# Lead, round pauses and expert order of a fused adaLN block: norms moved to ScalarE, gates and weight splits reordered on GpSimd

### What is the reference?

```python
mod = (silu(c) @ wmod).reshape(2, 6, 1, 128)
sa, ca, ga, sb, cb, gb = (mod[:, i] for i in range(6))
ga = (2 * (ga >= 0) - 1) * maximum(abs(ga), 0.25)      # gb likewise
h = layernorm(x) * (1 + ca) + sa
x = x + ga * attention(h)          # softmax(q k^T / sqrt(8)) v, then w_out
h = layernorm(x) * (1 + cb) + sb
x = x + gb * experts(h)            # top 2 of 8, three layers each, relu between
```

### What was edited?

1. The layer norm's application for the two late groups of the lead (`ln_norm(x_sb, 2, 0)` and `3`) goes from VectorE to ScalarE (`normal_rows`), with a bias `-mean * rstd` that GpSimd makes. TensorE's transposes of those groups, projections and `gate_rows` of the lead are put in another order, and the dummy matmuls go to another bank and are three fewer.
2. GpSimd's `residual_gates` runs before the first round's split instead of after the first round's shift.
3. `AHEAD` is 16 instead of 18.
4. The transpose of the maxima of round u+2 comes two slots after the end of round u's attends, once the accumulator is copied out; ScalarE copies the accumulator at once and the maxima two slots later.
5. In the tail, `spread_sums(0)`, `spread_sums(1)` and `project_out(0)` come some slots later each; `spread_sums(GB)` comes ahead of `gate_transposes(0)`.
6. In the expert stage from visit 5 on, GpSimd splits the weights of visit v before it scales the third layer of visit v-1.
7. The last group is copied, transposed, added and stored in two halves, the second store from ScalarE's queue.

```diff
     STEPS = ROUNDS * KT
-    AHEAD = 18
+    AHEAD = 16
     PARTS = 3
...
         minus_half = sb("minus_half", [P, NT])
+        mean_rstd = sb("mean_rstd", [P, GB * GT])
         xn = sb("xn", [P, 2, GT, E])
...
         win_in, wmod_in, c_in, bias_in, late_in = (sem(s) for s in ("win_in", "wmod_in", "c_in", "bias_in", "late_in"))
-        consts, stacks_set, gates_raw = (
-            sem(s) for s in ("consts", "stacks_set", "gates_raw"))
+        consts, stacks_set, gates_raw, shift_rdy = (
+            sem(s) for s in ("consts", "stacks_set", "gates_raw", "shift_rdy"))
         exp_c, silu_rdy, mod_mm, mod_rdy, gates_rdy, wout_rdy, xg_rdy = (
...
+        def half_tiles(n):
+
+            at = (G - 1) * GT + n * GT // 2
+            return slice(at, at + GT // 2)
+
+        def last_cols(n):
+
+            at = (G - 1) * W + n * W // 2
+            return slice(at, at + W // 2)
+
...
                     next_weights(v + 3)
-            for g in range(G):
+            for g in range(G - 1):
                 sp.wait_ge(out_rdy, g + 1)
                 sp.dma_start(out_t[:, tiles(g), :], y_out[:, tiles(g), :]).then_inc(out_done, 16)
-            sp.wait_ge(out_done, 16 * G)
+            sp.wait_ge(out_rdy, G)
+            sp.dma_start(out_t[:, half_tiles(0), :], y_out[:, half_tiles(0), :]).then_inc(out_done, 16)
+            sp.wait_ge(out_done, 16 * (G + 1))
...
                 rstd_of(g, 0)
+            link(nc.gpsimd.tensor_scalar(mean_rstd[:, :], mv[:, GB * GT:, 0], -1.0, None, ALU.mult))
+            pool.wait_ge(ln_rstd, G)
+            nc.gpsimd.tensor_tensor(mean_rstd[:, :], mean_rstd[:, :], rstd[:, GB * GT:], ALU.mult).then_inc(shift_rdy, 1)
             nc.gpsimd.memset(VS[:, :, :, D:D + 1], 1.0).then_inc(stacks_set, 1)
...
+            residual_gates()
             for u in range(ROUNDS):
...
                 shift_rows(u)
-                if u == 0:
-                    residual_gates()
                 if u == 1:
...
             rstd_of(GB + 1, G)
-            scale_last(4)
-            weights(5)
-            split_rows(GB)
-            weights(6)
-            split_rows(GB + 1)
-            for v in range(7, VISITS):
-                weights(v)
+            for v in range(5, VISITS):
+                split_weights(v)
+                scale_last(v - 1)
+                if v in (5, 6):
+                    split_rows(GB + v - 5)
+            scale_last(VISITS - 1)
...
                     upper_part((n + 2) // 2, n % 2)
+            def normal_rows(g):
+
+                act.wait_ge(shift_rdy, 1)
+                act.wait_ge(xnT_mm, g - 1)
+                for t in range(GT):
+                    at = g * GT + t
+                    ins = nc.scalar.activation(xn[:, g % 2, t, :], x_sb[:, at, :], ACT.Identity,
+                                               bias=mean_rstd[:, at - GB * GT:at - GB * GT + 1], scale=rstd[:, at:at + 1])
+                ins.then_inc(xn_rdy, 1)
+
+            normal_rows(GB)
+            act.wait_ge(mod_mm, 3)
+            nc.scalar.copy(g_raw[:, :, :, :], ps[:, AV, :].rearrange("p (m b e) -> p m b e", m=2, b=B)).then_inc(gates_raw, 1)
             modulate(GB, 0, GATE, 0, 1)
+            normal_rows(GB + 1)
             v_by_heads(0)
             modulate(GB + 1, 0, AV, 0, 1)
-            for j in range(2):
-                upper_part(GB, j)
-            v_by_heads(1)
-            act.wait_ge(mod_mm, 3)
-            nc.scalar.copy(g_raw[:, :, :, :], ps[:, AV, :].rearrange("p (m b e) -> p m b e", m=2, b=B)).then_inc(gates_raw, 1)
-            for j in range(2):
-                upper_part(GB + 1, j)
+            for n in range(2 * GB):
+                upper_part(GB + n // 2, n % 2)
...
             rows_of_max(0)
-            v_by_heads(G - 2)
-            v_by_heads(G - 1)
+            for g in range(1, G):
+                v_by_heads(g)
...
-
-            def window(u):
-
-                if u + 2 < ROUNDS:
-                    rows_of_max(u + 2)
-                output(u)
...
                     if 7 * j + slot in ENDED:
-                        window(ENDED[7 * j + slot])
+                        output(ENDED[7 * j + slot])
+                    u = ENDED.get(7 * j + slot - 2, ROUNDS)
+                    if u + 2 < ROUNDS:
+                        rows_of_max(u + 2)
...
             sums_out(2)
-            sums_out(3)
+            act.wait_ge(h3_mm, 2 * VISITS)
+            for n in range(2):
+                nc.scalar.copy(hT[:, last_cols(n)], ps[:, 3 + G, n * W // 2:(n + 1) * W // 2]).then_inc(accT_rdy, 1)
+            act.wait_ge(out_rdy, G + 1)
+            act.dma_start(out_t[:, half_tiles(1), :], y_out[:, half_tiles(1), :]).then_inc(out_done, 16)
...
             dve.wait_ge(bias_in, 16)
-            ln_norm(x_sb, 2, 0)
             rest_of(0, 0)
             rest_of(0, 1)
-            for n in range(2 * GB):
-                lower_part(n // 2, n % 2)
-                if n + 2 < 2 * GB:
-                    rest_of((n + 2) // 2, n % 2)
+            lower_part(0, 0)
+            lower_part(0, 1)
+            rest_of(1, 0)
             modulation(slice(2, 6), 2, 1)
-            ln_norm(x_sb, 3, 0)
-
+            rest_of(1, 1)
+            lower_part(1, 0)
+            lower_part(1, 1)
...
                     max_join(i // KT)
-                if i == AHEAD - 2:
+                if i == 14:
                     dve.wait_ge(bvo_mm, 1)
...
             add_back(2)
-            add_back(3)
+            for n in range(2):
+                dve.wait_ge(back_mm, G + n)
+                nc.vector.tensor_tensor(y_out[:, half_tiles(n), :],
+                                        ps[:, n, 0:W // 2].rearrange("p (t e) -> p t e", t=GT // 2),
+                                        x2[:, half_tiles(n), :], ALU.add).then_inc(out_rdy, 1)
...
                 for _ in range(times):
-                    mm(ps[:, AV, 0:P], ident[:, :], ident[:, :], start=True, stop=True)
+                    mm(ps[:, 0, 0:P], ident[:, :], ident[:, :], start=True, stop=True)
...
-                pe.wait_ge(hT_rdy, G)
                 for j, m in enumerate((2, 5)):
...
             modulation(range(2, 6), 1)
-            xn_transposes(GB, 0, GATE)
-            keep_busy(10)
+            gate_rows()
+            keep_busy(7)
...
                 ins.then_inc(av_mm, 1)
-                if kt == KT - 1 and u + 2 < ROUNDS:
-                    max_transpose(u + 2)
...
                 row_scores(i, 0)
-                if i < 2:
-                    project_v(2 * i)
-                    project_v(2 * i + 1)
-                if i == 2:
+                if i == 1:
+                    xn_transposes(GB, 0, GATE)
+                if i in (2, 3):
+                    project_v(2 * i - 4)
+                    project_v(2 * i - 3)
+                if i == 4:
+                    pe.wait_ge(gates_raw, 1)
                     xn_transposes(GB + 1, 0, AV)
-                if i in (3, 4):
-                    project_qk(GB, i - 3)
-                if i in (5, 6):
-                    project_v(2 * i - 6)
-                    project_v(2 * i - 5)
-                if i == 7:
-                    gate_rows()
-                if i in (8, 9):
-                    project_qk(GB + 1, i - 8)
-                if 10 <= i < 14:
-                    project_v(i - 2)
-                if 14 <= i < 16:
-                    project_v(2 * i - 16)
-                    project_v(2 * i - 15)
-                if i == KT + 4:
-                    pe.wait_ge(gates_raw, 1)
+                if 5 <= i < 9:
+                    project_qk(GB + (i - 5) // 2, (i - 5) % 2)
+                if i == 10:
                     max_transpose(0)
+                if 9 <= i < 15:
+                    project_v(2 * i - 14)
+                    project_v(2 * i - 13)
                 if i == 13:
...
-
-            def attends(j, slot):
-
-                for i in ATTENDS.get(7 * j + slot, []):
-                    attend(i)
...
                     attend(i)
+                u = ENDED.get(7 * j + slot - 2, ROUNDS)
+                if u + 2 < ROUNDS:
+                    pe.wait_ge(o_rdy, u + 1)
+                    max_transpose(u + 2)
...
                     max_transpose(1)
-                if j == TAIL:
-                    pe.wait_ge(tile_done, STEPS)
-                    spread_sums(0)
-                    spread_sums(1)
                 attends(j, 0)
...
                 attends(j, 1)
+                if j == TAIL:
+                    pe.wait_ge(tile_done, STEPS)
+                    spread_sums(0)
                 if j < TAIL:
...
                 if j == TAIL:
-                    project_out(0)
+                    spread_sums(1)
                 if j == TAIL + 2:
...
                 attends(j, 5)
+                if j == TAIL:
+                    project_out(0)
                 if AHEAD + 3 * j + 2 < STEPS:
...
             pe.wait_ge(probs_rdy, 2 * STEPS)
+            spread_sums(GB)
             pe.wait_ge(o_rdy, ROUNDS)
```

(8 more changed lines are left out.)

### What does the profiler show before the change?

One profiled execution on the slowest core, in us unless ns is written; L12 is line 12 of the kernel. 1 busy time (PEld: TensorE's weight loads), 2 busy tenths in 40 slices (PEclk: granted clock), 3 DMA queues, 4 the chain that ended last, 5 costly groups with the idle time before them and its releaser, 6 DMA issues.

```text
span 456.2 us, 9992 instructions
## 1 busy us (share of the span) xinstructions
PE 429.8 (94%) x3668; PEld 173.2 (38%) x3668; DVE 394.1 (86%) x523; ACT 358.5 (79%) x552; POOL 157.1 (34%) x318
## 2 busy tenths in 40 slices
PE   8896899999999999989999999999999999899996
PEld 7542222222222222222222222222245466566663
DVE  4999699999999999989999999999945487787474
ACT  1564698989989899878999989999847686678682
POOL 5808877122331212321212112121115143935330
PEclk9999799999999999999999999999979899999999
DMA  6134011203112032130312213120000053326343
GB/s 157 30 45 67 4 23 25 34 13 39 23 26 36 11 38 41 25 54 11 37 36 30 30 19 38 19 30 8 6 4 5 5 161 121 115 85 203 114 142 90
DMA packets 26299, 22.78 MB, mean 50 GB/s; under 512 B 8788, under 2 KB 21114, under 8 KB 26250
## 3 DMA queue, kind: packets, MB, share of 16 engines
q1 hardware_dynamic: 23434, 21.12, 22.9%
q0 software_dynamic: 2528, 0.43, 0.7%
q10 hardware_dynamic: 288, 0.59, 0.5%
HBM read 13.33 MB, written 1.11 MB: 32 GB/s over the span
## 4 chain that ended last, share of the span: by engine, by line
DVE 54%; PE 33%; POOL 5%; issue 4%; ACT 2%; DMA 1%; ACTq 0%; DVEq 0%; POOLq 0%
DVE tile_max L755 47%; PE ps L1082 7%; PE ps L1184 5%; PE ps L1160 4%; PE ps L1170 4%; PE ps L1068 4%; PE ps L1050 3%; PE ps L1127 1%; DVE neg_max L762 1%; POOL xg L465 1%; PE ps L1135 1%; ACT probs L639 1%; DMA x_sb<-in_L_attn_qkv_dram 1%; PE ps L995 1%; PE ps L1181 1%
## 5 line engine op out<-in xcount | busy, mean ns | idle before, releaser
L755 DVE TENSOR_REDUCE tile_max<-ps 128x2 f32<-128x1024 f32 x256 | 295.7, 1214 | 10.2 <-PE ps L1050 10.0
L639 ACT ACTIVATE probs<-ps 128x1024 f32<-128x1024 f32 x341 | 264.7, 808 | 44.2 <-PE ps L1068 39.6
L1082 PE MATMUL ps<-probs,VS 128*9 128x256 f32 x2048 | 145.4, 387 | 0.8 <-ACT max_rows L616 0.8
L1068 PE MATMUL ps<-QS,KS 51*128 51x512 bf16 x512 | 135.8, 386 | 3.6 <-ACT probs L639 1.5
L1050 PE MATMUL ps<-KS,QS 48*128 48x512 bf16 x512 | 119.7, 387 | 9.4 <-DVE tile_max L755 3.8
L1082 PEld LDWEIGHTS ps<-probs,VS 128*9 128x9 f32 x2048 | 39.7, 90 | 81.1 <-issue 52.3
L431 POOL DMA_DIRECT2D QS<-max_rows x64 | 35.6, 558 | 86.8 <-ACT max_rows L616 86.8
L1068 PEld LDWEIGHTS ps<-QS,KS 51*128 51x128 bf16 x512 | 33.7, 94 | 69.5 <-issue 35.7
L1050 PEld LDWEIGHTS ps<-KS,QS 48*128 48x128 bf16 x512 | 25.9, 93 | 74.8 <-DVE tile_max L755 47.5
L421 POOL TENSOR_TENSOR max_parts<-neg_max,zeros 128x8 bf16<-128x8 f32 x32 | 6.3, 197 | 120.7 <-DVE neg_max L762 120.7
L818 DVE TENSOR_TENSOR h_parts<-h1T,h_parts 128x512 fp32r<-128x512 f32 x32 | 24.2, 760 | 19.4 <-ACT h_parts L677 19.4
(11 more groups left out here) (127 smaller groups left out, 349.4 us busy)
## 6 DMA issues: line engine op xcount, KB each, us to landing
q_parts<-cw_rows_dram SPq DMA_DIRECT2D x16, 512.0 KB, 3.9
w<-in_L_ffn_w_dram SPq DMA_DIRECT2D x32, 64.0 KB, 2.3
attnT<-o_sb SPq DMA_DIRECT2D x126, 8.0 KB
KS<-k_parts SPq DMA_DIRECT2D x30, 48.0 KB
QS<-q_parts SPq DMA_DIRECT2D x30, 48.0 KB
x_sb<-in_L_attn_qkv_dram SPq DMA_DIRECT2D x4, 256.0 KB, 5.3
QS<-max_rows POOLq DMA_DIRECT2D x64, 3.0 KB, 1.9
w3s<-in_L_ffn_w_dram SPq DMA_DIRECT2D x16, 64.0 KB, 1.9
```

The lines of the kernel that those rows point to most:

```text
L639: nc.scalar.activation(probs[:, first % NH:first % NH + wide, :], ps[:, bank:bank + wide, :], ACT.Exp, scale=SCALE).then_inc(probs_rdy, wide)
L755: nc.vector.tensor_reduce(tile_max[:, (i // KT) % 4, i % KT, :], ps[:, bank:bank + 2, :], AX.X, ALU.max).then_inc(tile_done, 1)
L1068: mm(ps[:, ST0 + h % 3, :], KS[r:r + ROWS, slot, kt * P:(kt + 1) * P], QS[r:r + ROWS, slot, half * HALF:(half + 1) * HALF], start=True, st ...
L1082: ins = mm(ps[c * 32:c * 32 + D + 1, AV, 0:QW], VS[:, 2 * n + a, kt, 0:D + 1], probs[:, (2 * i + a) % NH, q * QW:(q + 1) * QW], start=(kt ...
```

### How long did it take before?

| what | value |
|---|---|
| three runs | 455.59, 458.92, 461.57 us (median 458.92) |
| the profiled execution: time, span | 458.01 us, 456.2 us |
| mean granted TensorE clock | 0.981 |
| busy: TensorE (PE), VectorE (DVE) | 429.8 us (94%), 394.1 us (86%) |
| busy: ScalarE (ACT), GpSimd (POOL) | 358.5 us (79%), 157.1 us (34%) |
| chain that ended last: DVE, PE, POOL | 54%, 33%, 5% of the span |
| row maxima on DVE | 256 of 1214 ns, 295.7 us busy |
| exponentials on ACT | 341 of 808 ns on average, 264.7 us busy |

### What was expected?

VectorE was taken to set the pace from the first row maximum to the last, at 331.3 us, and TensorE after that. The terms summed to 6 us: 458.9 - 6.0 = 452.9 us, 1.3% faster, range 446.5 to 459.

### Did it help?

The kernel now needs 2.2% more time.

The changed kernel takes 465.48 us (median of five runs, 465.31 to 471.15) against 458.92 us before (five runs, 455.59 to 463.21): a ratio of 1.0218, with a 95% interval from 1.0164 to 1.0273. It is slower; whether by more than 2% is not settled. The profiled execution is the one that took 471.15 us; its span is 469.2 us at a mean granted clock of 0.960, where the other four have spans of 463.4 to 463.8 us at 0.971 to 0.974.

What follows compares the result with a forecast made beforehand.

Steps and rivals of the forecast that it cites:

- from the first row maximum to the last VectorE sets the pace: Up to 331.3 us: VectorE busy 39.11 of 40 us in the loop; later transposes can win only its 10.0 us gaps.
- the way to the other side: Loop and tail: GpSimd's split has less room, key scores await shift rows 0.3 us in most rounds, tail clock falls; 463 us.
- The order of the lead: Lead: two 1.1 us norms leave VectorE, but first scores wait for stacks behind two more small GpSimd operations; counted 0.
- The loop's start: Loop opening: with 16 ahead it opens two steps sooner, GpSimd's gates already done, the wait for exponentials stays; wins 1.5 us.
- The wait for third-layer weights near 190 us: Near 190 us: GpSimd waits 7.6 us, VectorE loses 2.4; attends come closer to GpSimd's split rounds, winning about 1.5 us.
- The tail: After the last maximum: the tail starts half a turn further on when that maximum ends; wins 1 us.
- The expert stage: Expert stage: its 1.79 us wait for split weights goes; wins 1.5 us.
- The halved last group: End of the kernel: halving shortens the copy, the transposes and a 0.69 us add; wins 0.5 us.

### Why was the prediction wrong?

The forecast was 452.9 us, 1.3% faster; measured were 465.48 us, a ratio of 1.0218. The main cause is the lead of 16 row maxima instead of 18. With the lead alone put back to 18, the kernel takes 459.58 us and is level with the kernel before (ratio 1.0037, 0.9988 to 1.0086). With the transposes of the maxima back in their old place and the lead left at 16, it takes 472.01 us (ratio 1.0327); with both undone nothing is left of the loss (457.53 us, ratio 0.9989).

The step that failed first was "from the first row maximum to the last VectorE sets the pace", so that a change of order there could only win gaps and not lose time. The profile before had VectorE busy 39.11 of 40 us in the loop, and in the same row TensorE 39.08. TensorE had no slack either, and the shorter lead was counted as a gain of 1.5 us, its cost, less time for GpSimd's split, only in the way to the other side. The trace after shows TensorE's matmuls in program order: where a transpose waited 0.34 us and started at 148.94 us, the scores behind it started at 149.09 and 149.32. The Trainium skill says the same of matmuls ("TensorE: Matmul & The Clock Gate", section "The mechanism"): they start and end in program order, with no reordering. So a transpose that waits holds back the row scores behind it, and VectorE's idle time for late row scores went from 10.0 to 21.7 us. VectorE's maxima had 86.8% of the chain that ended last over three rounds of the loop before, and 19.8% after, where TensorE's matmuls have 69.0%. In these runs a wait of TensorE came out as time of the loop (three rounds hold about three of the 29 waits):

| lead, place of the transposes | TensorE's wait there or for copied maxima, whole run | three rounds | time, ratio |
|---|---|---|---|
| 18, behind the last attend (before) | 2.6 us, 1.9 of it near 200 us | 28.43 us | 1 |
| 18, behind the last attend (rest of the change kept) | 2.4 us, 2.1 of it near 200 us | 28.44 us | 0.9989 |
| 18, two slots later | 6.5 us for the copied accumulator, 0.5 us for the split | 29.09 us | 1.0037 |
| 16, two slots later (the change) | 6.1 us for the copy, 4.4 us for the split | 29.26 us | 1.0218 |
| 16, behind the last attend | 16.1 us, for the split | 30.07 us | 1.0327 |
| 16, three slots later | 16.7 us for the copied maxima, at the attends; 1.0 us for the split | 30.79 us | 1.0479 |

A round has 8 maxima. In its old place a round's transpose is due when the round two before it has ended, and its maxima must by then be joined by VectorE and split by GpSimd, which took 1.3 us from the end of the last maximum. 16 ahead are just two rounds, so those 1.3 us lie open: the split comes 0.56 us late on average, in all 29 rounds. With 18 ahead it was there in all but two or three. Two slots later it is there in 18 of 29 rounds with 16 ahead, but then the program lets ScalarE copy the accumulator first, as the two share a PSUM bank, and that copy is late by 0.34 us in those 18. The Trainium skill ("PSUM — Partial Sum Buffer", section "PSUM bank collisions raise a hardware error") says that a TensorE write beside another engine's access to the same bank and partitions is an error and not a stall. No run here shows such a collision.

The move of the transposes is thus worth about 1.1% at 16 (from 1.0327 to 1.0218). At 18 it makes the loop 0.65 us longer for each three rounds, 5.9 us over nine of them, and yet the whole time differs by no more than noise (459.58 against 457.53 us). The traces say where it went: from the 40th maximum to the 256th it was 261.9 us with the transposes two slots later and 261.4 us in their old place, as the latter lost 5.2 us in one stretch near 200 us, where GpSimd waited for third-layer weights and its split came 2.1 us late.

The other terms, one by one:

- The order of the lead, counted as 0. The first maximum was indeed no earlier (21.57 against 21.41 us). But GpSimd's two new operations took 0.80 and 0.21 us ahead of its stacks, TensorE stood still for 2.76 us instead of 2.09, and the granted clock of 20 to 30 us was 0.66 instead of 1.00. Ten more dummy matmuls kept the clock at 1.00 and brought the sixteenth maximum from 43.76 to 41.38 us, and the time was 465.87 us, level with 465.48. So the drop is real, and to remove it wins nothing that can be measured.
- The loop's start, forecast to win 1.5 us: no win. The wait of VectorE stays (3.62 us against 3.33), as it hangs on exponentials and copied maxima; with 16 ahead two fewer maxima are done when it begins. With the clock of 20 to 30 us held at 1.00, the 40th maximum ends at 76.89 us, against 73.22 us with 18 ahead and the old transposes; 0.8 us of the 3.7 was there at the sixteenth maximum, and about 0.6 is the slower loop (an estimate from 0.83 us for 24 steps). What the shorter lead costs here is not settled, as executions of the same code differ as much: from the sixteenth maximum to the 40th it was 35.4 us in the changed kernel (clock 0.66 from 43 to 58 us), but 33.1 us (0.77) with dummies in the tail alone, against 33.0 us (0.66) with the lead put back to 18.
- The wait for third-layer weights near 190 us, forecast to win 1.5 us because the attends come closer to the rounds that GpSimd splits: the size was right, the reason is not shown. All nine stretches of 24 steps after are within 0.1 us of each other, where one of them took 2.05 us more before. But that loss is also gone with the lead at 18 and the transposes two slots later, and with the lead at 16 and the transposes in their old place; either edit alone removes it, in loops that are slower in every stretch.
- The tail, forecast to win 1 us: not shown, and a loss came with the lead of 16. TensorE is then through with the loop's matmuls before the maxima are and stands still for 1.50 us until the sums are inverted, and the granted clock of the 12 us behind the last maximum is 0.57. Four dummy matmuls in that place kept it at 1.00 and took the kernel to 462.73 us (ratio 1.0108 instead of 1.0218); beside it, on the same chip, the kernel with dummies in the lead took 465.87 us. With the lead at 18, and no dummies, TensorE had no such wait, and those 12 us ran at 1.00. From the last maximum to the end it was 124.9 us before (mean granted clock 0.96), 126.6 in the profile after (0.92), 123.9 with dummies in the lead (0.94), and 118.4 and 118.5 in the two profiles of the changed tail at 18 ahead (1.00). So the new order of the tail did not lose by itself.
- The expert stage, forecast to win 1.5 us: the wait of 1.79 us did go, but the stage did not get shorter. From the first to the last matmul of the second layers it was 80.40 us before and 80.43 us after; TensorE now waits 1.4 us for the routing weights of the second half (0.4 before) and 0.8 us for its norms. The length is the same, within 0.1 us, in every other profile with the new order but one: with 16 ahead and the old place of the transposes it was 81.0 us.
- The halved last group, forecast to win 0.5 us: nothing. From the start of the last third-layer matmul to the end it was 5.44 us before and 5.45 after.

The way to the other side that was written down came to 463 us, near the measured time. Two of its parts did appear, less room for GpSimd's split and a lower clock in the tail. But its waits were to be of key scores for the shift rows, in most of the 32 rounds; no such wait is in the trace after, and it was the transposes that waited. The range (446.5 to 459 us) was too low because the loop was allowed no loss at all outside that one sentence.

What stays open: how the 5.9 us between 465.48 and 459.58 us, which the lead of 16 costs with the transposes two slots later, are shared out. The loop has about 1.6 us of them by the traces (263.5 against 261.9 us from the 40th maximum to the 256th), and filling the stand in the tail gave 2.75 us by the medians. The rest, about 1.5 us, has no run of its own. The opening of the loop does not clearly show it: the 40th maximum ended at 78.16 us with the lead put back to 18, and at 77.97 us with 16 ahead and dummies in the tail.

### What carries over to other kernels?

Before a change of order in a loop, look at the second busiest engine in the same row: where two engines are both busy 98% of a stretch, a wait of 0.3 us put into the stream of the other one comes out as time of the loop, though the engine that is named as the bottleneck has the same work as before. How far one stage runs ahead of another can be worth more than the two steps it costs at the start: here it is what let a slow side path (join and split, 1.3 us) land before it was due, and what set which engine arrived first at the end of the loop. And a wait that is taken away from one engine is won only if nothing else on that stage's path ends just behind it: here 1.79 us in the experts and a halved last group gave nothing.

### What was not expected of the hardware?

- A stand of TensorE of 1.50 us between busy stretches was followed by a granted clock of 0.57 over 12 us (of the levels 1.2 and 2.4 GHz, mostly the lower) in two profiles, and by 1.00 in two others. Those two have the transposes of the maxima in their old place or a slot later still, and a slower loop up to there (30.07 and 30.79 us for three rounds instead of 29.26). With about 1.2 us of dummy work in its place it was 1.00. The work of those 12 us was 58 matmuls at 0.57 and 107 with the dummies.
- Ahead of the first row scores the clock went with the length of the stand in these profiles: after 1.56 and 2.09 us it was 1.00 from 20 to 30 us (with the lead at 18 and the old place of the transposes, and in the kernel before); after 2.76 us in the changed kernel 0.66, and after 2.60 us with dummies in the tail 0.61.
- One small operation of GpSimd on 128x8 elements, the negation of the means, took 0.80 us in the changed kernel, where it began together with a VectorE operation of 0.69 us on two tensors, and 0.26 us with dummies in the lead, where that operation began only after it.
